# A bidirectional scan kernel: the second half of the token mixer and its norm move inside the text unit's scan

### What is the reference?

```python
# token mixer, on 1024 image tokens of width 64
q, k, v = x @ Wq + bq, x @ Wk + bk, x @ Wv + bv
retained = einsum('bts,bsd->btd', gamma * einsum('btd,bsd->bts', q, k), v)
y = retained @ Wo + bo
h = where(y >= 0, y, prelu_a * y)
h = concatenate([h, txt], axis=1)                  # 1024 + 512 text tokens
# two Mamba blocks on the layer norm of h, one forward, one on the flipped sequence
h = h + attn(layernorm(h))
#   each: rmsnorm, in_proj, convolution of 4 taps, silu, then
#   delta = softplus(dt @ dt_w.T + dt_b)
#   state = exp(delta * A) * state + delta * B * xc      (a scan over 1536 tokens, 128 channels x 16 states)
#   y = sum over states of (state * C) + xc * D, times silu(z), times out_proj
h = h + ffn(layernorm(h))                          # applied to the 767 top-ranked tokens
```

### What does the change do?

All eight matrices of gamma are still loaded on one queue, but those after the first are issued when the text unit's weights have come. The text unit's projections are put ahead of most of the mixer, its `delta` and `du` are made on VectorE in place of GpSimd, and two weight copies go from ScalarE to GpSimd. Three mixes stand before the scan. The other five stand in it, one in each of the first five pairs, between its two scans, and their scores use the U banks 4 and 5 between one pair's `du` and the next. Both PReLUs and both norms of the image run inside the unit. The products with C of the first unit are written into gamma's first half, and their sums are taken after the mixer has released the Y bank. The diff, cut to its core:

```diff
-        y_part = front[:, 0:4 * 2 * CH].rearrange("p (s i t) -> p s i t", s=4, i=2)
+        y_later = front[:, 0:4 * 2 * CH].rearrange("p (s i t) -> p s i t", s=4, i=2)
...
+        y_first = gamma[:, 0, :, :].rearrange("p (s i) t -> p s i t", i=2)
...
+        def y_part(J):
+            return (y_first if J < PAIRS else y_later)[:, J % 4]
...
+        SCORE_BANK = [0, 2, 2, 4, 4, 4, 4, 4]
+        FIRST_MIXED = 3
+        MIXING = NI - FIRST_MIXED
...
+        NORM_BEHIND = {1: LN_OPS + 7, 2: 2 * LN_OPS, 5: 2 * LN_OPS + 7, 6: 3 * LN_OPS}
...
             for i in range(8):
                 hh, s = i // 4, 2 * (i % 4)
+                if i == 1:
+                    sp.wait_ge(ssm_in, 16)
                 sp.dma_start(gamma[:, hh, s:s + 2, :],
                              T["gamma_t"][s * P:(s + 2) * P, cols(hh)].rearrange("(s p) t -> p s t", p=P))\
...
                 if J == 0:
+                    pool.wait_ge(sc_mixed, 4)
+                if J in NORM_BEHIND:
+                    pool.wait_ge(ln, NORM_BEHIND[J])
+                if J == PAIRS:
                     pool.wait_ge(ret_mm, 2 * NI)
-                    pool.wait_ge(ln, LN_OPS * 2 + 7)
...
-            finish_delta(0)
-            delta_x(0)
...
+            pool.wait_ge(ssm_in, 16)
+            g_.tensor_copy(pick[:, :, :], W["fold"].rearrange("p (m o) -> p m o", o=1).to_broadcast([P, 32, NS]))\
+                .then_inc(pick_done, 1)
...
-                    if j == 3 and u + 1 < NU:
+                    if j == (4 if u == 0 else 3) and u + 1 < NU:
                         finish_delta(u + 1)
                     if j == 4 and u + 1 < NU:
...
-                a.activation(r_t[:, hh, :], bank[4 + hh][:, :], ACT.Copy).then_inc(ret_copied, 1)
+                a.activation(r_t[:, hh, :], Y_BANK[:, :], ACT.Copy).then_inc(ret_copied, 1)
...
+            def silu_z(u):
+                d, c = UNITS[u]
+                act.wait_ge(z_copied, u + 1)
+                a.activation(sz[:, d, cols(c)], sz[:, d, cols(c)], ACT.Silu).then_inc(z_done, 1)
             def session(u):
-                d, c = UNITS[u]
                 nc.scalar.preload_act_table_set("silu_and_others")
                 silu_x(u, SIDE)
-                act.wait_ge(z_copied, u)
-                a.activation(sz[:, d, cols(c)], sz[:, d, cols(c)], ACT.Silu).then_inc(z_done, 1)
+                if u == 1:
+                    silu_z(0)
+                silu_z(u)
...
+            act.wait_ge(ssm_in, 16)
+            a.activation(a_neg[:, :], W["a_log"], ACT.Exp).then_inc(a_exp, 1)
+            normed(2)
             values()
-            normed(2)
...
+            nc.scalar.preload_act_table_set("silu_and_others")
             act.wait_ge(prep_mm, 1)
             a.activation(delta_w[:, :, :], SIDE[:, 0:2 * DI].rearrange("p (d c) -> p d c", d=2), ACT.Copy).then_inc(prep_a, 1)
-            nc.scalar.preload_act_table_set("silu_and_others")
             silu_x(0, Y_BANK)
-            d, c = UNITS[0]
-            act.wait_ge(z_mm, 1)
-            a.activation(sz[:, d, cols(c)], SIDE[:, :], ACT.Silu).then_inc(z_done, 1)
+            nc.scalar.preload_act_table_set("natural_log_exp_and_others")
             raw(0)
-            nc.scalar.preload_act_table_set("natural_log_exp_and_others")
             softplus(0)
             b_copy(0)
-            c_copy(0)
-            retained(0)
-            retained(1)
-            root(0)
             act.wait_ge(prep_v, 3)
             decays(0)
+            c_copy(0)
+            z_copy(0)
             decays(1)
-            normed(0)
-            z_copy(1)
...
-            for u in range(NU):
+            decays(2)
+            retained(0)
+            decays(3)
+            root(0)
+            decays(4)
+            normed(0)
+            decays(5)
+            z_copy(1)
+            decays(6)
+            session(1)
+            retained(1)
+            raw(1)
+            softplus(1)
+            decays(7)
+            b_copy(1)
+            root(1)
+            c_copy(1)
+            decays(8)
+            normed(1)
+            decays(9)
+            z_copy(2)
+            for u in range(1, NU):
...
             def score(p):
                 hh, s = divmod(2 * p, NI)
-                pe.wait_ge(gamma_in[p], 16)
-                at_least(pe, sc_mixed, p - 1)
+                pe.wait_ge(k_copied, 1 + s // TC)
+                pe.wait_ge(q_copied, 2)
+                if p == 2:
+                    pe.wait_ge(sc_mixed, 2)
+                if p >= FIRST_MIXED:
+                    pe.wait_ge(drive_done, p - FIRST_MIXED + 1)
                 for i in range(2):
                     rows = slice(DM * i, DM * i + DM)
-                    mm(bank[2 * (p % 2) + i][:, :], k_ext[rows, (s + i) * P:(s + i + 1) * P], q_ext[rows, cols(hh)])\
+                    mm(bank[SCORE_BANK[p] + i][:, :], k_ext[rows, (s + i) * P:(s + i + 1) * P], q_ext[rows, cols(hh)])\
                         .then_inc(sc_mm, 1)
             def retain(p):
                 hh, s = divmod(2 * p, NI)
                 pe.wait_ge(sc_mixed, p + 1)
+                if s == 0:
+                    pe.wait_ge(silu_done, 1)
+                    at_least(pe, ret_copied, hh)
                 for i in range(2):
-                    mm(bank[4 + hh][DM * i:DM * i + DM, :], v_all[:, s + i, :], mixed[:, 2 * (p % 2) + i, :],
+                    mm(Y_BANK[DM * i:DM * i + DM, :], v_all[:, s + i, :], mixed[:, 2 * (p % 2) + i, :],
                        start=s == 0, stop=s == NI - 2).then_inc(ret_mm, 1)
...
-                pe.wait_ge(silu_done, 1)
-                o = 256 * hh
+                if hh == 0:
+                    pe.wait_ge(z_copied, 1)
                 for i in range(TC):
-                    last = mm(Y_BANK[:, o + i * DM:o + (i + 1) * DM], r_t[:, hh, i * P:(i + 1) * P], W["w_o2"])
+                    last = mm((SIDE, Y_BANK)[hh][:, i * DM:(i + 1) * DM], r_t[:, hh, i * P:(i + 1) * P], W["w_o2"])
...
                 at = CH * c + (2 if d == 0 else 3)
                 pe.wait_ge(xn_copied, needs(d, c))
                 if u == 0:
-                    pe.wait_ge(prep_a, 1)
+                    pe.wait_ge(prep_v, 2)
+                    pe.wait_ge(c_copied, 1)
                 at_least(pe, added, u - 2)
                 mm(SIDE[:, :], gate_w[:, d, :], x_pair[:, at:at + CH]).then_inc(z_mm, 1)
             def conv_x(u, target):
                 d, c = UNITS[u]
                 o = CH * c + (0 if d == 0 else 3)
-                at_least(pe, z_copied, u)
+                pe.wait_ge(xn_copied, needs(d, c))
+                if u == 0:
+                    pe.wait_ge(prep_v, 1)
+                else:
+                    pe.wait_ge(z_copied, u + 1)
...
                 if J < 2:
-                    pe.wait_ge(sc_mixed, NI - 1 + J)
+                    pe.wait_ge(sc_mixed, 1 + 2 * J)
...
-                light = {0: {0: 3, 1: 2, 4: 1, 6: 1}, 1: middle, 2: middle, 3: middle, 4: {**middle, 7: 2},
+                light = {0: {1: 3, 2: 2, 6: 1}, 1: middle, 2: middle, 3: middle, 4: {**middle, 7: 2},
...
                 if J == 0:
-                    pe.wait_ge(ret_copied, 2)
+                    pe.wait_ge(v_copied, 1)
+                    pe.wait_ge(xn_copied, 1)
+                if 0 < J <= MIXING:
+                    pe.wait_ge(sc_mixed, J + FIRST_MIXED)
...
             turn(2)
-            pe.wait_ge(k_copied, 1)
-            pe.wait_ge(q_copied, 2)
             score(0)
             prepare_delta()
-            pe.wait_ge(k_copied, 2)
+            conv_x(0, Y_BANK)
             score(1)
-            pe.wait_ge(ssm_in, 16)
-            pe.wait_ge(prep_v, 2)
-            conv_z(0)
-            conv_x(0, Y_BANK)
+            raw_delta(0)
             pe.wait_ge(v_copied, 1)
             retain(0)
-            raw_delta(0)
+            pe.wait_ge(pick_done, 3)
+            b_rows(0)
             score(2)
             retain(1)
-            pe.wait_ge(pick_done, 5)
-            b_rows(0)
-            score(3)
-            c_rows(0)
-            retain(2)
-            score(4)
-            retain(3)
-            score(5)
-            mixer_out(0)
-            pe.wait_ge(xn_copied, 1)
-            retain(4)
-            score(6)
-            retain(5)
-            score(7)
-            retain(6)
-            retain(7)
             for i in range(2):
                 spread_delta(0, i)
+            for i in range(2):
                 spread_du(0, i)
-            mixer_out(1)
+            c_rows(0)
+            conv_z(0)
             for i in range(2):
                 spread_delta(1, i)
-                spread_du(1, i)
-            turn(0)
-            pe.wait_ge(prep_v, 7)
-            conv_z(1)
-            for i in range(2):
-                spread_du(2, i)
-            conv_x(1, SIDE)
...
-            for J in range(END):
+            def both_du(J):
+                for i in range(2):
+                    spread_du(J, i)
+            def both_delta(J):
```

(190 more changed lines are left out.)

### What does the profiler show before the change?

How to read it: one execution, slowest core, us unless ns; L and a number is a source line. 1 busy time by engine, 2 the same in 40 slices (tenths; PEclk the granted TensorE clock), 3 DMA queues, 4 the chain that set the end, 5 groups by cost and what they waited for, 6 DMA issues and landing times. The chain is left out here.

```text
span 275.5 us, 3356 instructions; the slowest of 8 cores (269.3 to 275.5 us)
## 1 busy us (share of the span) xinstructions
PE 248.6 (90%) x1033; PEld 96.5 (35%) x1033; DVE 232.0 (84%) x329; ACT 130.6 (47%) x215; POOL 133.2 (48%) x73
## 2 busy tenths in 40 slices
PE   7799999899988999999999999999959995888790
PEld 3442233433233333432343334233412342233450
DVE  2552478497998999999999999999999998879994
ACT  1362603311793687439834784369521343121840
POOL 3000300026559768965886679665935651472101
PEclk9958999558999999999999999999986999599997
DMA  5994000000000000000000000000000000000002
GB/s 143 269 313 157 2 0 1 0 0 0 1 2 0 0 0 2 0 2 2 0 0 0 0 2 1 0 2 0 1 0 2 0 1 0 2 0 0 0 4 57
DMA packets 4841, 6.68 MB, mean 24 GB/s; under 512 B 2292, under 2 KB 2420, under 8 KB 4824
## 3 DMA queue, kind: packets, MB, share of 16 engines
q1 hardware_dynamic: 4000, 5.47, 6.8%
q10 hardware_dynamic: 824, 1.00, 1.3%
HBM read 6.07 MB, written 0.39 MB: 23 GB/s over the span
## 5 line engine op out<-in xcount | busy, mean ns | idle before, releaser
L430 ACT ACTIVATE psum<-psum,a_neg 128x512 f32<-128x512 f32 x96 | 60.2, 659 | 78.2 <-PE psum L559 76.8
L305 POOL TENSOR_TENSOR front<-states,c_all 128x1024 f32<-128x1024 f32 x23 | 54.1, 2355 | 58.9 <-DVE stat L964 26.9
L559 PE MATMUL psum<-delta,pick 32*128 32x512 f32 x192 | 78.2, 654 | 0.0
L559 PE MATMUL psum<-du,pick 32*128 32x512 f32 x192 | 67.5, 667 | 9.3 <-DVE states L988 8.4
L305 POOL TENSOR_TENSOR front<-gamma,c_all 128x1024 f32<-128x1024 f32 x24 | 56.5, 2353 | 26.2 <-DVE gamma L1005 21.6
L988 DVE TENSOR_TENSOR states<-psum,b_all 128x1024 f32<-128x1024 f32 x48 | 58.0, 1207 | 7.3 <-PE psum L559 5.8
L1005 DVE TENSOR_TENSOR_SCAN states<-psum,states 128x512 f32<-128x512 f32 x48 | 57.8, 1247 | 2.3 <-ACT psum L430 2.3
L1005 DVE TENSOR_TENSOR_SCAN gamma<-psum,gamma,states 128x512 f32<-128x512 f32 x32 | 39.2, 1268 | 0.0
L559 PEld LDWEIGHTS psum<-delta,pick 32*128 32x128 f32 x192 | 25.3, 188 | 31.8 <-issue 29.8
L559 PEld LDWEIGHTS psum<-du,pick 32*128 32x128 f32 x192 | 25.6, 193 | 21.3 <-issue 19.5
L559 PE MATMUL psum<-zeros 128*128 128x512 f32 x60 | 32.7, 652 | 0.0
(11 more groups left out here) (129 smaller groups left out, 248.0 us busy)
## 6 DMA issues: line engine op xcount, KB each, us to landing
gamma<-in_gamma_t SPq DMA_DIRECT2D x8, 512.0 KB, 13.8
ssm_weights<-in_pack_ssm ACTq DMA_DIRECT2D x1, 708.0 KB, 12.4
front<-in_first SPq DMA_DIRECT2D x1, 504.0 KB, 5.6
ffn_weights<-in_pack_ffn SPq DMA_DIRECT2D x1, 360.0 KB, 13.2
out<-x_rms SPq DMA_DIRECT2D x1, 256.0 KB, 2.7
mix_weights<-in_pack_mix ACTq DMA_DIRECT2D x1, 128.5 KB, 10.2
resid<-in_txt ACTq DMA_DIRECT2D x1, 128.0 KB, 8.5
out<-x_rms SPq DMA_DIRECT2D x1, 128.0 KB, 2.8
```

Of the source, the lines that this page charges most:

```text
L305: g_.tensor_tensor(y_part[:, J % 4, :, :], h[d][:, 2 * j:2 * j + 2, :], c_all[:, u % 2, :].rearrange("p (o t) -> p o t", o=1).to_broadcast ...
L430: a.activation(o[:, :], o[:, :], ACT.Exp, scale=a_neg[:, n:n + 1]).then_inc(decay_done, 1)
L559: return t_.matmul(o, lhsT, rhs, start=start, stop=stop, **kw)
```

### What were the times without the change?

| | |
|---|---|
| median of 3 runs | 275.5 us (274.66 to 275.8) |
| time of the profiled execution | 277.25 us |
| its span on the slowest core, core 7 | 275.5 us |
| spans of the other seven cores | 269.3 to 272.9 us |
| busy on core 7: TensorE | 248.6 us |
| VectorE | 232.0 us |
| ScalarE | 130.6 us |
| GpSimd | 133.2 us |

### What happened to the run time?

The edit cost 1.1% of the run time.

The forecast was faster and the kernel became slower. After the change it took 278.3 and 278.7 us against 275.6 us before (the median of four runs now), a ratio of 1.0113 with a 95% interval of 1.0071 to 1.0154. Two more runs after, of 282.5 and 282.7 us, were in a slower state and stand outside the ratio, and the execution profiled before (277.25 us) was in that state too. The profiled execution after took 278.72 us, and its spans are 273.6 to 276.9 us.

What follows compares the result with a forecast made beforehand. VectorE was taken to set the pace in a scan entered late. First scan at 27, plus 36.9 + 6.1 + 6 + 5.5, put the boundary at 81.5 us, 9.7 earlier: forecast 266 us, between 259 and 273, chance 0.86 faster.

Steps and rivals of the forecast that it cites:

- The first scan at about 27 us: Text unit's start: first scan at about 27 us, a little before the old `du` (33.6 us) plus one product and decay.
- That this is 27 us earlier: Start of the scan: the first scan moves 27 us earlier than the old one, read at 54.30 us.
- Five mixes, a PReLU and a norm are put off and paid in the scan, 12 us: Work put off into the scan, not removed: five mixes of 1.22 us, 6.1 us, and one PReLU and norm, about 6 us.
- 2.5 us for the five rounds in which scores and `du` share two banks, and 3 us for GpSimd's hand-over at the unit's end: Text unit: U-bank rounds of some 5 us against VectorE's 4.8, allowed 2.5; GpSimd's fifth product and next delta delayed, allowed 3.
- Behind that point the work is as before: From the second unit's first scan on, work is unchanged, so the time moves by what this boundary moves, 9.7 us earlier.
- The strongest way to slower, half clock in the five rounds: TensorE waits in the bank round, clock stays 1.2 GHz, matmuls double: 22 us above the sum, 288 us; slower given 0.08.

### Why was the prediction wrong?

The main cause of the measured outcome, 1.1% slower, is the second unit, which takes 32.7 in place of 28.3 us from its first scan to that of the third. The change also put two things there one pair of tiles later: the chain that prepares the third unit (ScalarE's silu session, delta, the B and C rows) and the projection of the text unit. So a scan waits 1.0 us for ScalarE, and VectorE's addition of the projection 2.8 us for TensorE. With that part alone undone the kernel took 274.0 us, 0.999 of before. With only the projection put ahead of the spreads of delta and du it took 276.3 us and the unit 30.5 us. So half of the unit's loss is the projection's place, and half the lateness of the chain.

The expected gain is missing because the scan starts 22.8 us earlier and its first unit, the text unit, lasts 22.9 us longer. An earlier start on the engine that sets the pace is worth only the idle time that it removes there: ahead of the scan VectorE's idle time fell by 12.1 us (23.4 to 11.3 on core 0), and the text unit and the second unit took back 6.5 and 3.3 of it as idle time, and 5.6 went into new or lengthened work, 3.5 of it small operations that were held beside GpSimd.

Step by step, as the prediction put it:

- **The first scan at about 27 us.** The number came out, 26.3 on the median core, but not from its working: the old `du` at 33.6 us, with a spread of 1.12 and a product of 1.22 behind it, gives 35.9 us before any decay. `du` came at 23.7 us, 9.9 earlier, and no sum in the prediction shows that; it was a lucky estimate.
- **That this is 27 us earlier.** It was 22.8. The old first scan was read as 54.30 us, on the slowest core; the other seven cores had it between 47.7 and 51.6. This is 4.5 us of the miss, and a reading error: the start and the end of the stretch were both that core's, but the price was put on all.
- **Five mixes, a PReLU and a norm are put off and paid in the scan, 12 us.** The mechanism is right. With the five mixes cut to 8 columns, which leaves out most of their product with gamma, the boundary (the first scan of the second unit) came 5.4 us earlier and the time fell from 0.999 to 0.981 of before, to 268.6 us. Before, that work ran ahead of the scan, where VectorE was idle for 23.4 of 49.0 us.
- **2.5 us for the five rounds in which scores and `du` share two banks, and 3 us for GpSimd's hand-over at the unit's end.** Too small: the text unit grew by 22.9 us where 17.6 were forecast. VectorE's idle time in the unit grew by 6.5 us. The first mix alone waits 2.47 us, because its score stands behind the C rows, the gate and the next delta in TensorE's queue, and on core 0 the named waits of the rounds add up to 5.0 us. Two more stand behind the rounds, for which the sum had nothing: 1.50 us for a spread behind the convolution and 2.17 us for the output projection of the mixer's second half. The hand-over was about the right size, but it is lengthened work and not a wait: beside GpSimd, three small VectorE operations took 4.0 in place of 0.5 us. Eight buffers for the products with C, which take GpSimd's wait for the late sums away, freed these 3.5 us and held two other operations for 1.9 us, so that the boundary moved by only 1.6 us. The second unit gave that back at a granted clock of 0.60 in 80 to 90 us (the two clock levels are 1.2 and 2.4 GHz); that the clock is the reason is read from the trace and was not tested.
- **Behind that point the work is as before.** This is the step that turned the sign. The diff moves the projection, the session and the rows in the second unit by one pair, in lines that its printed cut leaves out, and the prediction priced nothing for it. They cost 4.4 us.
- **The strongest way to slower, half clock in the five rounds.** It did not happen: the granted clock was 0.83 in 30 to 40 us and 1.00 from 40 to 70 on the slowest core.

The three misses, 4.5 + 5.3 + 4.4 us, make the forecast 9.7 us gain a loss of 4.5; the median core's span grew by 5.5, so that 1.0 us stays unexplained. The measured time grew less, by 3 us, mostly because it is the slowest core's: in 25 more runs of the kernel before (median 274.5 us) the slowest core stands 3.0 us over the median core, and in the two runs after that the ratio uses, 1.2 us. Open is what each wait of the text unit would give back by itself, and what would be left of the gain without GpSimd's hold-ups; no run took those away whole.

### What carries over to other kernels?

Price an earlier start by the idle time that it removes on the engine that sets the pace, not by the shift of its first instruction: work that moves from that engine's idle time into its busy time is paid in full. Read every line of the diff that shifts a queue by a step, also those behind the part that the change is about, and ask which in-order wait now stands ahead of the pacing engine. Read a stage's start on all cores before it is used as a price.

### What did the runs show of the hardware that was not expected?

VectorE operations that read SBUF twice, and small scalar ones, are held for the rest of a running GpSimd operation, and the hold shows as their duration, not as idle time: 128x8 operations took 0.63, 1.12 and 2.27 us in place of 0.17, each ending within 0.04 us of a GpSimd product or sum, and in the run that made the second unit's delta and `du` on VectorE two 128x512 ones took 2.17 and 2.71 in place of 0.69. Scans and products with one operand in PSUM ran beside the same GpSimd operations at their usual 2.33 and 1.22 us.

The Trainium skill, "SBUF — State Buffer", section "Who interferes with whom", states that a VectorE instruction with two SBUF inputs contends with a GpSimd instruction that reads SBUF, and that one with at most one SBUF input does not contend outside the modes in which VectorE uses both of its ports for one tensor. The same page, section "Summary: rules for kernel authors", adds that of two that contend the later one is blocked until the first has finished. The traces agree: 2.27 in place of 0.17 us for the kind with two SBUF inputs, 1.22 and 2.33 unchanged for the products and scans.
